# Rounded attention's output stage: queries and keys turned two batches ahead, the next batch's scores and exponents made during this one's rounding

## The edit

ScalarE, VectorE and TensorE get another order in the rounded passes. TensorE makes the turned scores of batch i + 1 instead of i, and turns queries and keys of i + 2 instead of i + 1. ScalarE first copies the queries of i + 2, then does the first half's exponent of i + 1, the copies of the turned output of i - 1, and the second half's exponent; before, it did both exponents of i, the output's copies and the queries of i + 1. VectorE puts the copy of the parts and the first half's rounding ahead of the copy to o, and the keys' copy between the two halves' rounding; before, the copy to o came first and both roundings, the keys' copy, the residual step and the copy of the parts followed.

```diff
@@ vector: new function, with the code that stood at the end of the body @@
+                        def parts_of(j, u):
+                            v.wait_ge(*qk_in.after(j))
...
+                            v.tensor_copy(hd[:, u, 0:H, D:D + 3].rearrange("p (c j) k -> p k j c", j=4),
+                                          pa.rearrange("p k (j c) -> p k j c", c=4)).then_inc(heads.up(), 1)
@@ vector: body @@
+                            if F and rounded:
+                                parts_of(i + 2, u)
+                            if A and rounded:
+                                round_probs(i, 0)
                             if T_:
                                 j = i - 1
                                 v.wait_ge(*o_turned.after(j))
...
+                            if F and rounded:
+                                copy_k(i + 2, u)
                             if A and rounded:
-                                round_probs(i, 0)
                                 round_probs(i, 1)
-                            if S and not quant:
+                            if S and not quant and not rounded:
                                 copy_k(k, w)
...
-                            if F and rounded:
-
-                                j = i + 2
-                                v.wait_ge(*qk_in.after(j))
...
@@ scalar: body @@
-                            if A:
-                                exp(i, 0)
-                                if rounded:
-                                    exp(i, 1)
+                            if F and rounded:
+                                j = i + 2
+                                act.wait_ge(*qk_turned.after(j))
+                                if later(j, 2):
+                                    act.wait_ge(*scores_t.after(j - 2))
+                                act.copy(qT[:, u].rearrange("p c q -> p (c q)"), qk_bank(0)).then_inc(qk_up.up(), 1)
+                            if S and rounded:
+                                exp(k, 0)
                             if T_ and rounded:
                                 divided_up(i - 1)
-                            if S:
+                            if S and rounded:
+                                exp(k, 1)
+                            if A and not rounded:
+                                exp(i, 0)
+                            if S and not rounded:
                                 act.wait_ge(*qk_turned.after(k))
-                                if rounded:
-                                    if later(k, 2):
-                                        act.wait_ge(*scores_t.after(k - 2))
-                                elif later(k, 1):
+                                if later(k, 1):
                                     act.wait_ge(*scores_all.after(k - 1))
-                                act.copy(qT[:, w if rounded else 0].rearrange("p c q -> p (c q)"), qk_bank(0)).then_inc(qk_up.up(), 1)
+                                act.copy(qT[:, 0].rearrange("p c q -> p (c q)"), qk_bank(0)).then_inc(qk_up.up(), 1)
@@ tensor: round_body @@
-                            if A:
-                                score_t(i, u, 0)
-                                score_t(i, u, 1)
+                            if S:
+                                score_t(k, w, 0)
+                                score_t(k, w, 1)
                             if T_:
                                 turn_output(i - 1)
-                            if S:
-                                turn_qk(k, w)
+                            if F:
+                                turn_qk(i + 2, u)
                             if T_:
                                 turn_divided(i - 1, w)
                                 project_output(i - 1)
```

More of the change, by code:

```diff
@@ L696, in round_probs @@
                                             ALU.subtract).then_inc(p_int.up(), 1)
+                        def parts_of(j, u):
+                            v.wait_ge(*qk_in.after(j))
+                            pa = W["parts"][:, j] if type(j) is int else \
+                                W["parts"][:, bass.ds(j, 1)].rearrange("p a k h -> p (a k) h")
+                            v.tensor_copy(hd[:, u, 0:H, D:D + 3].rearrange("p (c j) k -> p k j c", j=4),
+                                          pa.rearrange("p k (j c) -> p k j c", c=4)).then_inc(heads.up(), 1)
                         def copy_k(k, w):
```

## What the kernel has to compute

```python
q = _fake_quant(q, NBITS); k = _fake_quant(k, NBITS); v = _fake_quant(v, NBITS)
scores = jnp.einsum('bhqd,bhkd->bhqk', q, k) * scale
probs = jax.nn.softmax(scores, axis=-1)
probs = _fake_quant(probs, SMBITS, always_zero=True)   # delta = max(x) / levels
out = jnp.einsum('bhqk,bhkd->bhqd', probs, v)
out = out.transpose(0, 2, 1, 3).reshape(bsz, sq, D)
return out @ Wo + bo
```

## Baseline

| | |
|---|---|
| time, median of 3 runs | 7784.55 us (7783.2 to 7786.44) |
| profiled execution, its own time | 7787.0 us |
| its span | 7785.2 us |
| PE busy over the span | 6061.6 us (78%) |
| DVE busy | 4178.9 us (54%) |
| ACT busy | 3570.7 us (46%) |
| first rounded pass, exponents (L796) from | 5169.5 us |
| second rounded pass, exponents until | 6747.8 us |
| PE, DVE, ACT busy in 5200 to 5500 us | 234.05, 228.86, 191.72 us of 300 |
| the same in 6430 to 6730 us | 234.25, 229.47, 192.12 us of 300 |
| granted clock in both stretches | 1.00 |

### One profiled run, no edit

The page is one execution under the profiler, slowest core; times in us unless marked ns, Lnnn a source line. Parts: engine busy times, 40 slices in busy tenths (PEclk is TensorE's granted clock), DMA queues, the critical chain, the costliest instruction groups (busy, mean ns, idle before and its releaser), DMA issues. The chain is left out here.

```text
span 7785.2 us, 175567 instructions
## 1 busy us (share of the span) xinstructions
PE 6061.6 (78%) x58872; PEld 3909.2 (50%) x58872; DVE 4178.9 (54%) x7888; ACT 3570.7 (46%) x9034; POOL 2375.7 (31%) x3452
## 2 busy tenths in 40 slices
PE   4788878887887989999999772247783237699999
PEld 3555545553334667777777541124452114344454
DVE  4388867776884124343433557667566767511111
ACT  0266634444553124443444339976327986411111
POOL 0277645554552000000000445521345531111110
PEclk9899989996556999999999995569995559899999
DMA  4400011110002531111111123322233322200000
GB/s 137 149 0 0 0 43 44 44 44 17 0 0 75 193 108 37 36 37 40 36 37 37 77 90 112 110 75 72 92 132 108 112 88 71 68 10 9 9 9 12
DMA packets 354139, 461.53 MB, mean 59 GB/s; under 512 B 120064, under 2 KB 229696, under 8 KB 353760
## 3 DMA queue, kind: packets, MB, share of 16 engines
q1 hardware_dynamic: 330464, 433.68, 18.2%
q10 hardware_dynamic: 23552, 26.23, 0.9%
HBM read 264.71 MB, written 195.05 MB: 59 GB/s over the span
## 5 line engine op out<-in xcount | busy, mean ns | idle before, releaser
L2068 ACT ACTIVATE junk<-ps,bias,const 128x128 bf16<-128x128 f32 x2048 | 959.3, 1332 | 6.2 <-DVE bias L2022 6.2
L2068 ACT ACTIVATION_READ_ACCUMULATOR junk<-ps,bias,const 128x1 f32 x2048 | 937.2, 1078 | 0.0
L2097 PE MATMUL ps<-kT,qT 32*128 32x128 bf16 x2048 | 157.7, 302 | 673.7 <-ACT qT L2081 440.1
L2004 POOL TENSOR_SCALAR nat<-nat,const 128x288 f32<-128x288 f32 x384 | 544.6, 1427 | 408.0 <-DMA nat<-qkv_dram 392.7
L2332 PE MATMUL ps<-actT,wu 128*128 128x512 f32 x1152 | 515.9, 600 | 3.4 <-ACT actT L2314 3.4
L2305 ACT ACTIVATE gel<-ps,bu 128x512 f32<-128x512 f32 x144 | 92.0, 684 | 808.1 <-PE ps L2339 808.1
L2097 PEld LDWEIGHTS ps<-kT,qT 32*128 32x128 bf16 x2048 | 88.5, 124 | 742.8 <-ACT junk L2068 700.3
L2618 POOL COPY row<-x 128x288 f32 (+1 forms) x128 | 54.8, 429 | 1295.2 <-PE ps L2730 1294.8
L2019 DVE TENSOR_REDUCE negm<-ps 128x8 f32<-128x1024 f32 x256 | 313.5, 1225 | 253.8 <-PE ps L2097 253.8
L348 POOL TENSOR_TENSOR row<-row,gain 128x288 f32<-128x288 f32 x320 | 254.2, 794 | 527.4 <-DVE row L343 527.4
L2671 ACT ACTIVATE P<-ps 128x2048 f32<-128x2048 f32 x128 | 240.4, 1878 | 352.3 <-PE ps L2714 352.3
(11 more groups left out here) (286 smaller groups left out, 15752.7 us busy)
## 6 DMA issues: line engine op xcount, KB each, us to landing
qkv_dram<-nat SPq DMA_DIRECT2D x128, 432.0 KB, 2.4
nat<-qkv_dram SPq DMA_DIRECT2D x128, 432.0 KB, 3.3
q_dram<-hd SPq DMA_DIRECT2D x128, 384.0 KB, 2.4
v_dram<-vs SPq DMA_DIRECT2D x64, 512.0 KB, 3.6
hd<-q_dram SPq DMA_DIRECT2D x128, 256.0 KB, 2.6
hv<-v_dram SPq DMA_DIRECT2D x128, 136.0 KB
v_dram<-vs ACTq DMA_DIRECT2D x32, 512.0 KB, 3.2
hd<-v_dram SPq DMA_DIRECT2D x64, 256.0 KB, 2.7
```

What stands on the lines that cost most here:

```text
L2004: last = g.tensor_scalar(r, r, const[:, 3 + m:4 + m], const[:, 8 + m:9 + m], ALU.mult, ALU.max)
L2068: last = act.activation(junk[:, n, :], ps[:, 2 * h + b_, 128 * c:128 * c + 128], ACT.Exp, bias=bias[:, u, n:n + 1], scale=const[:, 6:7], a ...
L2097: last = pe.matmul(ps[:, j, 128 * c:128 * c + 128], qT[r, u, c, :], kT[r, u, c, :], start=True, stop=True, skip_group_check=True)
```

## Expected

The prediction took a ring of dependent steps, not a full engine, to set the pace; 0.71 us, with waits 0.75, times 128 added 96 us, giving about 7880 us, range 7840 to 7920.

## On the chip

Run time went up by 3.3%.

The kernel after the change took 8040.73 us (median of 4 runs, 8033.96 to 8061.81), beside 7785.49 us for the kernel before in the same rounds: a ratio of 1.0333, interval 1.032 to 1.0346, or 255 us slower. 7880 us with a range of 7840 to 7920 had been forecast.

What follows compares the result with a forecast made beforehand.

Steps and rivals of the forecast that it cites:

- the ring: Two rounded passes: dependent steps from attended values through o and oaT to the projection set the pace, about 5.5 us per batch.
- making the exponents a batch early removes nothing from the ring: Rounded passes: scores, exponents and rounding lie beside the pace-setting steps, and no wait for rounding ends last before the values.
- the two detours: VectorE's rounding ahead of o and ScalarE's exponent ahead of oaT run side by side, costing the later: 0.75 us with waits.
- ScalarE's detour: qT copy of 0.57 us and one exponent of 1.12 delay oaT from 5303.60 to 5304.31: 0.71 us.
- VectorE's detour: First half's rounding, two passes of 0.69 us, stands ahead of the copy to o, giving oaT at 5304.15 to 5304.3.
- the granted clock stays at 1.00: Rounded passes: the forecast time included no price for a lower clock, mentioned only as a possibility.
- A lower clock: A longer loop could lower the granted clock and make the kernel slower still; no size or chance given.

## Looking back

### Why the prediction had the direction right, the ring nearly, and the time wrong

The main cause of the 255 us is that two pieces of work were put into the ring of dependent steps that sets the pace (values, ScalarE's copy oT, transposes, VectorE's copy to o, transposes, ScalarE's copy oaT, projection), and that TensorE, which waits more in the longer ring, lost its upper clock for long stretches. With the copy to o put back ahead of the roundings and the copies to oaT ahead of the exponents, and everything else of the change kept, the kernel took 7820.55 us and the clock stood at 1.00 in the middle of both passes; with the change whole it took 8040.73 us, and 7785.49 before. Of the 255 us, 93 (averaged over the passes) to 107 (0.85 us for each of 126 batches at the upper clock) are the ring's own, and most of the rest is the lower clock.

- **That making the exponents a batch early removes nothing from the ring: right.** In the middle of the passes (5200 to 5500 us and 6430 to 6730) the matmuls of the values never waited for the rounding before, and no run with the early exponents was faster than the kernel before. With both detours gone it still cost 0.17 us per batch at the upper clock (5.69 against 5.52). The trace gives the reason, which no run tested alone: P has one buffer, so the next batch's exponent waits for this batch's rounding and then holds up ScalarE's copy of the values. This third cost was missed.
- **That the two detours cost 0.75 us per batch, about 96 us: near in size, and a little low.** With 16 extra transposes per batch filling TensorE's wait, which held the clock at 1.00, the kernel took 7890.09 us and the passes 6.33 us per batch against 5.59: 0.74 us each, 93 us in all. That it fits so closely is in part luck, since the 5.59 hold some batches at the lower clock: between batches at the upper level the ring grew from 5.52 us to 6.37 with the transposes in and to 6.40 without them, 0.85 to 0.88 us.
- **That ScalarE's detour ends last and VectorE's close before it: true only without a term that was missed.** Putting the oaT copies ahead of the exponent alone, with the extra transposes in, saved only 2 us (7888.18 against 7890.09): VectorE's detour ended just as late, since its second rounding pass took 1.06 to 1.16 us and not the 0.69 that was used. That pass now runs beside GpSimd's bias addition, which itself took 1.25 to 1.37 us for 0.80. With the addition cut to 8 channels the pass took 0.69 us again, ScalarE's detour did end last, and the ring at the upper clock was 6.19 us: 0.67 above the kernel before, near the 0.71 worked out for that detour. The stretch adds the other 0.2 us. It could have been looked for: in the trace of before the addition ran from 5301.38 us, just where the moved rounding was to start (5301.45).

```profile
5301.38 0.81 POOL L634 TENSOR_TENSOR x<-y,bo 128x288 f32 x1 [4.58 <-DVE y L753]
```

- **The step that failed: that the granted clock stays at 1.00.** A lower clock was named, but in a side sentence, with no price and outside the range. Holding the clock up with extra transposes took 8040.73 - 7890.09 = 151 us off, more than the ring itself costs. Over 5200 to 5600 us the granted clock averaged 0.76; at the lower level, 1.2 GHz, the projection takes 3.54 us for 1.92, and one batch 8.97 us for 6.31. The price of a batch at the lower level could have been read before: the kernel before ended its first pass there, with the last two projections 7.96 us apart. How long the level would last could not.

```profile
5524.18 3.54 PE L966 MATMUL ps<-wo,oaT 128*128 128x288 f32 x6 [0.65 <-ACT oaT L427]
...
5532.14 3.54 PE L966 MATMUL ps<-wo,oaT 128*128 128x288 f32 x6 [0.61 <-ACT oaT L427]
```

- **That the fall follows from the longer ring and not from the new order: shown by the kernel before with nothing but an idle-making pass.** A VectorE pass of 0.83 us ahead of the copy to o lengthened the ring at the upper clock by 0.72 us, 91 us over both passes, and made the kernel 310 us slower (8101.32 us). One of 0.43 us lengthened it by 0.32 us, 40 us in all, and made it 205 us slower in the median of runs that reached from 7923.65 to 8067.01 us; even the fastest was 133 us slower. At the upper level TensorE was busy 78% of the time before, some 70% after the change, and 82% with the extra transposes, whose ring was as long as after the change (6.37 us) and whose clock stayed up. So it is TensorE's waiting that goes with the fall, and the ring's length only through it.

The Trainium skill, "TensorE: Matmul & The Clock Gate", section "What's actually happening", says that the array's clock is gated down by default and that activity of TensorE releases it. The traces agree: the level fell where TensorE waited more, and idle-filling transposes alone brought the mean over 5200 to 5600 us from 0.76 back to 0.98, with 1.00 in the middle of the pass.

The Trainium skill, "SBUF — State Buffer", section "Who interferes with whom", says that VectorE in a two-port mode and GpSimd take a shared pair of ports in turn, the later one blocked until the other's instruction ends. The timeline fits that: GpSimd's addition started at 5302.86 beside a rounding pass of 5302.82 and lasted until 5304.22, and the next rounding pass, started at 5303.72, ended at 5304.78, 0.56 us after it. With 8 channels the addition still took 0.76 us, from 5310.33 to 5311.09, where the rounding pass of 5310.29 ended at 5311.04. That the rounding passes run in such a mode is inferred from this fit; no run shows it directly.

What stays open is how the clock's share of the time depends on the ring. It isn't in order of length: with the 8-channel addition (ring 6.19 us) the kernel took 8087.94 us and with the pass of 0.83 us (6.24 us) 8101.32, both slower than the changed kernel with its ring of 6.40 us, 8040.73.

### What to carry to other kernels

Before moving work ahead of something, draw the ring of steps that sets the pace and ask of each moved instruction whether it now stands, on its own in-order engine, ahead of a member of that ring; here a rounding ahead of one copy and an exponent ahead of another cost 0.85 to 0.88 us per batch for nothing. Ask too which engine the moved instruction will now run beside: 0.2 us of it came from GpSimd's addition. Where TensorE is the engine with the most work but waits in a ring, a longer ring is to be priced twice, once in time and once at the lower clock: here the clock held up was worth 151 us, beside some 100 for the ring. When the granted clock has fallen, cheap extra transposes in TensorE's wait tell the two terms apart in one run.

### What the runs showed of the hardware that was not expected

- The granted clock gave way early: a VectorE pass of 0.43 us per batch, which took the ring at the upper clock from 5.52 us to 5.84, cost 205 us in the median, and the 4 runs of that kernel lay 143 us apart (7923.65, 7982.89, 8009.12 and 8067.01), where the kernel before varied by 20 (7775.85 to 7795.5).
- Work that does nothing can pay: 16 transposes per batch, 1.06 us together, took 151 us off.
- GpSimd's addition over 128x288 and VectorE's rounding pass over 128x1024 f32 slow each other when they meet: from 0.80 to 1.36 us and from 0.69 to 1.06 us.
